# State-space mixer between two expert layers: decays computed in two pairs, one scan in front of each product, scans begun eight tiles later

## The chip, the core and the metric

The kernel runs on one core of a Trainium2 chip. A core has four compute engines, each with its own instruction queue: TensorE (PE, matrix products into PSUM), VectorE (DVE), ScalarE (ACT, functions by table) and GpSimd (POOL). SyncE (SP) issues the transfers here. Engines wait for one another through semaphores only, and each works through its queue in order. The metric is device time in microseconds, the median of three runs.

## What is computed

The input is 4 sequences of 1024 tokens of width 128. Three layers follow one another, each normalised in front and added to its input:

```python
x = x + 0.5 * ffn(layernorm(x))       # 64 experts of 88, top 8 of the best 4 groups of 8, and a shared part of 176
x = x + attn(layernorm(x))            # a selective scan
x = x + 0.5 * ffn(layernorm(x))       # the same ffn
```

The expert layer weights `silu(x @ Wg.T) * (x @ Wu.T) @ Wd.T` of every expert by its routing weight (0 for those not chosen), so it is computed densely. The middle layer's core is

```python
dA  = exp(delta[..., None] * A)                       # 128 channels x 64 states
dBx = delta[..., None] * Bm[:, :, None, :] * x[..., None]
def step(h, inputs):
    dA_t, dBx_t, C_t = inputs
    h = dA_t * h + dBx_t
    return h, jnp.einsum('bdn,bn->bd', h, C_t)
```

with delta, B and C from products of a short convolution of the input. All is in float32.

## The kernel before

**Tiles and slots.** Tokens are cut into 8 blocks of 512. A block in one of the two expert layers is a job; there are 16 (`JOBS`), the second layer's mixed in between the first's as blocks become ready. The experts' 5808 hidden rows (44 tiles of 128 routed, the rest shared) make 46 tiles, and 16 x 46 = 736 slots. In slot t TensorE makes the tile's gate and up rows (`gate_up`, three float16 products each: high by high, high by low, low by high), ScalarE takes silu of the gate rows (`silu`), VectorE multiplies by the up rows (`prod`, writes `hid`), GpSimd multiplies by the routing weights (`hidden`), and TensorE adds the tile to the job's output three slots later (`down`). Gate and up rows and every other product take turns in four PSUM banks (`RING`), so TensorE can run two tiles ahead of its readers.

**Steps.** The scan of a block has 64 states of 128 channels, cut into 16 sets of four. A set on a block is a step (`MACROS`, 128 of them), spread over the slots from `FIRST_SLOT` to `LAST_SLOT`, so that a step has four or five slots (`macro_start`, `IN_MACRO`: step, slot in the step, slots in it). A step has four parts, c = 0 to 3. TensorE spreads B for the step (`spread`), ScalarE makes four decays (`decays`, exponentials of replicated delta), VectorE multiplies the spread B by replicated delta times x (`dbx`) and runs the scan (`scan`), GpSimd multiplies by the C row (`term`), TensorE folds the four terms into the output in the step after (`add`). The decays for a step are made in the step before.

**Tables.** Silu and the exponentials are in different tables of ScalarE, so each set of exponentials stands between two table loads, in slots listed in `EXPONENTIALS`.

**Around it.** Each job needs a normalisation, logits and 27 routing operations on VectorE (`chain`), cut into pieces (`PARTS`) that `PREPARE` gives to slots; where a piece has `True`, GpSimd waits for its end before it goes on (`keep_away`). Each block of the middle layer needs a normalisation, products and a softplus (`MIXER`). After it SyncE copies delta (`m_sq`) and delta times x (`m_cent`) 32 partitions at a time to `rep`, 16 transfers each (`replicate`), and loads the C rows from DRAM (`load_c_rows`), all in one queue. Job 0 is prepared in front of slot 0, with all its routing.

Of the kernel before, what the change touches and what calls it, by code (L numbers as in the profile page):

```python
# [19 lines left out]
WAYS = 4  # L20
# [11 lines left out]
QUADS = -(-TILES // QUAD)  # L32
ROUTED_SCALE = 2.5
# [17 lines left out]
FIRST_SLOT, LAST_SLOT = 66, 664  # L51
# [9 lines left out]
for _m in range(MACROS):  # L61
    _n = macro_start(_m + 1) - macro_start(_m)
    for _s in range(_n):
# [8 lines left out]
FIRST_STEPS = (MEAN, VAR, SCALE, LOGITS, TURN, LAY)  # L72


PARTS = (((2, 0, 4, True),), ((2, 4, 13, True), (3, 13, 15, False)), ((2, 15, 18, True),),
         ((2, 18, 19, False), (3, 19, 22, True)), ((2, 22, 27, True),))
EXTRA = {"first job": 11, "first block": 54, "first decays": 63, "last job": LAST_SLOT + 11}
STARTS = sorted([*range(16, FIRST_SLOT - 10, 5), 58, 62, *map(macro_start, range(MACROS)), *range(LAST_SLOT + 11, SLOTS, 1)])
EXPONENTIALS = sorted({*map(macro_start, range(MACROS)), *EXTRA.values()})
# [6 lines left out]

for _j in range(1, NJOBS):
# [8 lines left out]
    for _start, _parts in zip([s for s in STARTS if s >= _exp + (3 if _last else 4)], PARTS):  # L96
        for _behind, *_part in _parts:
            _at = _start + _behind
            prepare_at(_at, _j, ROUTE, *_part)
# [27 lines left out]
def downs_at(slot):  # L127


    j, i = divmod(slot, TILES)  # L130
    late = {3: (), 4: (0,), 5: (1, 2)}
# [12 lines left out]
def macaron(nc, x_in, w_up, w_delta, w_b2, w_bc, w_down, vecs_in, a_log, gate_wt, gate_bias,  # L144
            weights_in, wd_in, row_of_expert_in, states_in, fold_in, eye_in, eye16_in, centre_in, out):
    ctx = ExitStack()
    with ctx:
# [64 lines left out]
        s_gate_w, s_small, s_wd = sem("gate_weights_loaded"), sem("small_loaded"), sem("wd_loaded")  # L212
# [24 lines left out]
        s_rep, s_bcst = [[sem(f"{name}{k}") for k in range(2)] for name in ("replicated", "bc_stored")]  # L237
# [75 lines left out]
        def _(sp):  # L313
# [8 lines left out]
            load(s_gate_w, (centre[:, :], centre_in), (eye[:, :], eye_in), (gate_w_sb[:, :], gate_wt), (gate_b_sb[:, :], gate_bias),  # L322
# [4 lines left out]
            load(s_wd, (wd[:, 0:half], wd_in[:, 0:half]))  # L327
            for c in range(2, QUADS):
                load_quad(c)
            load(s_wd, (wd[:, half:], wd_in[:, half:]))  # L330
# [695 lines left out]
```

## Time and profile before

| | us |
|---|---|
| three runs | 2158.41, 2161.89, 2153.18 |
| median | 2158.41 |
| the profiled execution, whole | 2156.45 |
| its span | 2154.6 |

The profile is of one execution. PE is TensorE's products, PEld its loads of weights, which overlap them. A group's row has the engine's busy time, the mean of one, and the time that the engine stood idle in front of them with what ended it. Times of a timeline count from the start of the span. An engine's busy share is over the whole span; a stretch can look quite different.

### The profile page before, as it was taken

To read this page: it belongs to the slowest core of one execution; us is meant where nothing else is said; L and a number is where in the kernel's file an instruction comes from. 1 tells how busy PE (TensorE), PEld (TensorE's weight loads), DVE (VectorE), ACT (ScalarE), POOL (GpSimd) and SP (SyncE) were. 2 spreads that over 40 slices of the span, in tenths; PEclk is the share of its full clock that TensorE was granted. 3 is DMA by queue.
4 is the path that set the end of the run, shared out by engine and by line. 5 is a ranking of instruction groups with operands and counts; after the bars stand their busy time and mean duration, and the time that the engine had idled before them with its cause. 6 is when DMAs were issued, how large, how long until landed. Compare 5 with 4: busy or idle time off the path is not lost. (4 is left out here: it accounts for less than half of the span.)

```text
span 2154.6 us, 25410 instructions
## 1 busy us (share of the span) xinstructions
PE 1959.6 (91%) x7776; PEld 811.5 (38%) x7776; DVE 1698.9 (79%) x2689; ACT 1228.5 (57%) x1803; POOL 1614.8 (75%) x1527
## 2 busy tenths in 40 slices
PE   6995999899999989899899989998999899999999
PEld 3442343333333433334333333343333333333444
DVE  5643988888789888898889879888898698997533
ACT  3433666655666556666566666565656566664322
POOL 2653887888679878887788878777888688888554
PEclk9998999999999999999999999999999999999999
DMA  6002000201021001100120002000200021000000
GB/s 230 1 1 54 20 20 20 60 20 21 24 54 25 18 17 48 41 20 20 36 53 16 20 26 58 25 15 25 59 21 20 25 59 25 20 25 15 1 6 5
DMA packets 43770, 68.58 MB, mean 32 GB/s; under 512 B 13937, under 2 KB 14833, under 8 KB 43249
## 3 DMA queue, kind: packets, MB, share of 16 engines
q1 hardware_dynamic: 43632, 66.95, 11.7%
q8 instruction: 61, 1.00, 0.2%
q14 instruction: 77, 0.62, 0.1%
HBM read 45.93 MB, written 4.19 MB: 23 GB/s over the span
## 5 line engine op out<-in xcount | busy, mean ns | idle before, releaser
L934 POOL TENSOR_TENSOR hid<-hid,rw 128x512 f32<-128x512 f32 x704 | 894.6, 1278 | 379.8 <-DVE hid L824 259.4
L645 ACT ACTIVATE silu_g<-bank 128x512 f32<-128x512 f32 x736 | 427.4, 596 | 734.4 <-PE bank L392 728.2
L392 PE MATMUL bank<-hid,wd 128*128 128x512 f32 x1472 | 766.5, 605 | 4.6 <-POOL hid L934 2.5
L824 DVE SCALAR_TENSOR_TENSOR hid<-bank,silu_g 128x512 f32<-128x512 f32 x736 | 495.3, 680 | 329.3 <-PE bank L392 187.0
L945 POOL TENSOR_TENSOR arena<-arena 128x512 f32<-128x512 f32 x512 | 652.4, 1277 | 75.8 <-DVE arena L852 52.0
L392 PE MATMUL bank<-xh,wg_high 128*128 128x512 f16 x1472 | 444.4, 384 | 67.5 <-ACT silu_g L645 60.5
L392 PE MATMUL bank<-xh,wu_high 128*128 128x512 f16 x1472 | 442.8, 383 | 64.5 <-DVE hid L824 35.8
L842 DVE TENSOR_TENSOR bank<-bank,arena 128x512 f32<-128x512 f32 x512 | 354.8, 693 | 53.3 <-PE bank L392 30.1
L638 ACT ACTIVATE arena<-arena,a_neg 128x512 f32<-128x512 f32 x512 | 327.2, 710 | 31.6 <-DMA arena<-m_cent 30.5
L852 DVE TENSOR_TENSOR_SCAN arena<-arena,carry,bank 128x512 f32<-128x512 f32 x256 | 327.7, 1280 | 9.0
L392 PEld LDWEIGHTS bank<-hid,wd 128*128 128x128 f32 x1472 | 275.1, 193 | 136.7 <-issue 34.9
L392 PEld LDWEIGHTS bank<-xh,wg_high 128*128 128x128 f16 x1472 | 132.1, 98 | 515.2 <-issue 306.1
L852 DVE TENSOR_TENSOR_SCAN arena<-arena,bank 128x512 f32<-128x512 f32 x256 | 312.4, 1220 | 9.2 <-ACT arena L638 0.5
L392 PE MATMUL bank<-xh,wu_low 128*128 128x512 f16 x736 | 281.4, 382 | 0.0
L392 PE MATMUL bank<-xh,wg_low 128*128 128x512 f16 x736 | 281.2, 382 | 0.0
L392 PEld LDWEIGHTS bank<-xh,wu_high 128*128 128x128 f16 x1472 | 129.7, 98 | 281.9 <-DVE hid L824 116.8
L687 ACT ACT_TABLE_LOAD x132 | 169.4, 1283 | 2.3
L671 ACT ACT_TABLE_LOAD x132 | 169.4, 1283 | 2.3
L392 PE MATMUL bank<-arena,fold 128*32 128x512 f32 x1024 | 137.9, 611 | 1.3 <-POOL arena L945 1.1
L392 PEld LDWEIGHTS bank<-xh,wg_low 128*128 128x128 f16 x736 | 72.6, 99 | 88.7 <-issue 3.0
L392 PEld LDWEIGHTS bank<-xh,wu_low 128*128 128x128 f16 x736 | 72.3, 98 | 87.9 <-issue 1.7
L943 POOL COPY carry<-arena 128x1 f32<-128x1 f32 x256 | 48.8, 191 | 56.8 <-DVE arena L852 53.6
(104 smaller groups left out, 839.7 us busy)
## 6 DMA issues: line engine op xcount, KB each, us to landing
arena<-bc_rows SPq DMA_DIRECT2D x512, 64.0 KB, 2.1
arena<-m_sq SPq DMA_DIRECT2D x128, 64.0 KB, 2.0
arena<-m_cent SPq DMA_DIRECT2D x128, 64.0 KB, 2.0
arena<-weights_in SPq DMA_DIRECT2D x11, 512.0 KB, 10.6
wd<-wd_in SPq DMA_DIRECT2D x2, 1472.0 KB, 12.3
bc_rows<-bc_sb SPq DMA_DIRECT2D x8, 256.0 KB, 2.1
out<-x SPq DMA_DIRECT2D x8, 256.0 KB, 2.2
x<-x_in SPq DMA_DIRECT2D x1, 1792.0 KB, 20.9
```

What stands on the lines that cost most here:

```text
L392: return pe.matmul(dst, lhsT, rhs, start=start, stop=stop)
L638: act.activation(decay[WAYS * (u % D_RING) + c], rep[n % 2][c], ACT.Exp, scale=a_neg[:, c * SETS + q:c * SETS + q + 1]).then_inc(s_dec, 1)
L645: act.activation(silu_g[:, t % S_RING * BLK:(t % S_RING + 1) * BLK], bank[:, at(("g", t)), :], ACT.Silu, scale=1.0 / WS).then_inc(s_silu, 1)
L671: act.preload_act_table_set("natural_log_exp_and_others")
L687: act.preload_act_table_set("silu_and_others")
L824: dve.scalar_tensor_tensor(hid[:, t % H_RING * BLK:(t % H_RING + 1) * BLK], bank[:, at(("u", t)), :], 1.0 / WS if i < ROUTED_TILES else 1. ...
L842: dve.tensor_tensor(INFLOW, SPREAD, rep[n % 2][WAYS + c], ALU.mult).then_inc(s_dbx, 1)
L852: dve.tensor_tensor_scan(state[WAYS * (u % U_RING) + c], decay[WAYS * (u % D_RING) + c], INFLOW, carry[:, q, c:c + 1] if n % 2 else 0.0, A ...
L934: pool.tensor_tensor(h, h, rw[:, j % 2 * BLK:(j % 2 + 1) * BLK], ALU.mult).then_inc(s_hid, 1)
L943: pool.tensor_copy(carry[:, q, c:c + 1], s[:, BLK - 1:BLK]).then_inc(s_kept, 1)
L945: pool.tensor_tensor(s, s, c_row[u % C_RING], ALU.mult).then_inc(s_term, 1)
```

## The change

Three things of the order of work change.

The routing of job 0, with its transposition and the spreading of its rows (`TURN`, `LAY`), moves from ahead of slot 0 into slots 0 to 5, in five pieces. The first down products therefore begin in slot 6 and catch up by slot 11. The halves of the later weights are made in other slots (`HIGHS`, `LOWS`), and the waits for the first tables and for `wd` are split.

`FIRST_SLOT` is 74, so that the 128 steps lie in 590 slots, 50 of them with four. The copies of delta and of delta times x have semaphores of their own, and the decays wait for the first alone.

In a step, the four decays are made as two and two, in the step's slots 0 and 2, each pair between table loads of its own. The four scans, one each, stand in front of the products of slots 0 to 3, and so do the terms in front of the hidden rows. Before, two scans stood in front of the first product, one behind it and one behind the second. Routing pieces start in slot 1 of a step and not in slot 2.

```diff
-FIRST_SLOT, LAST_SLOT = 66, 664
+FIRST_SLOT, LAST_SLOT = 74, 664
...
-FIRST_STEPS = (MEAN, VAR, SCALE, LOGITS, TURN, LAY)
+FIRST_STEPS = (MEAN, VAR, SCALE, LOGITS)
...
-PARTS = (((2, 0, 4, True),), ((2, 4, 13, True), (3, 13, 15, False)), ((2, 15, 18, True),),
+PARTS = (((1, 0, 4, True),), ((1, 4, 13, True), (3, 13, 15, False)), ((1, 15, 18, True),),
...
-EXPONENTIALS = sorted({*map(macro_start, range(MACROS)), *EXTRA.values()})
+EXPONENTIALS = sorted({*(macro_start(m) + s for m in range(MACROS) for s in (0, 2)), *EXTRA.values()})
...
+for _slot, *_part in ((0, 0, 9), (1, 9, 15), (2, 15, 18), (3, 18, 22), (4, 22, ROUTE_STEPS)):
+    prepare_at(_slot, 0, ROUTE, *_part, False)
+prepare_at(5, 0, TURN)
+prepare_at(5, 0, LAY)
...
+    if slot <= 11:
+        return {6: (0,), 7: (1,), 8: (2, 3), 9: (4,), 10: (5, 6), 11: (7, 8)}.get(slot, ())
...
             def replicate(n):
-                sp.wait_ge(s_dl, n + 1)
-                sp.wait_ge(s_dx, n + 1)
                 if n >= 2:
                     sp.wait_ge(s_scan, WAYS * SETS * (n - 1))
-                for k, src in enumerate((m_sq, m_cent)):
-                    for c in range(WAYS):
-                        for s in range(WAYS):
-                            sp.dma_start(rep[n % 2][WAYS * k + c][s * CH:(s + 1) * CH, :],
-                                         src[c * CH:(c + 1) * CH, :]).then_inc(s_rep[n % 2], 16)
+                sp.wait_ge(s_dl, n + 1)
+                for c in range(WAYS):
+                    for s in range(WAYS):
+                        sp.dma_start(rep[n % 2][c][s * CH:(s + 1) * CH, :], m_sq[c * CH:(c + 1) * CH, :])\
+                            .then_inc(s_rep[n % 2], 16)
+                sp.wait_ge(s_dx, n + 1)
+                for c in range(WAYS):
+                    for s in range(WAYS):
+                        sp.dma_start(rep[n % 2][WAYS + c][s * CH:(s + 1) * CH, :], m_cent[c * CH:(c + 1) * CH, :])\
+                            .then_inc(s_rep_x[n % 2][c], 16)
...
-            pe.wait_ge(s_gate_w, 16 * 6)
+            pe.wait_ge(s_centre, 16)
...
-                for c in range(WAYS):
+                for c in (2 * half, 2 * half + 1):
...
-                    if m is not None and s == 0 and m < MACROS - 1:
-                        decays(m + 1)
+                    if m is not None and s in (0, 2) and m < MACROS - 1:
+                        decays(m + 1, s // 2)
...
-                if m is not None and s == 0:
-                    for c in range(2):
-                        dbx(m, c)
-                        scan(m, c)
+                if m is not None and s < WAYS:
+                    dbx(m, s)
+                    scan(m, s)
                 prod(t)
-                if m is not None and s < 2:
-                    dbx(m, 2 + s)
-                    scan(m, 2 + s)
...
-                if m is not None and s == 0:
-                    term(m, 0)
-                    term(m, 1)
+                if m is not None and s < WAYS:
+                    term(m, s)
...
-                if m is not None and s in (1, 2):
-                    term(m, 1 + s)
```

Where it moves instructions, first VectorE at the start of the program. `wg_low` and `wu_low` are the low halves of the weights, `route` and `gscore` the routing's tiles, `hid` the product of a tile. Before:

```order
5 L858 SCALAR_TENSOR_TENSOR wg_low<-arena,wg_high 128x512
6 L858 SCALAR_TENSOR_TENSOR wu_low<-arena,wu_high 128x512
7 L743 TENSOR_SCALAR route<-route 128x256
8 L734 TENSOR_TENSOR route<-route,gate_b_sb 128x256
9 L734 TENSOR_TENSOR route<-route 128x128 x2
```

And after, at the same place:

```order
5 L877 SCALAR_TENSOR_TENSOR wg_low<-arena,wg_high 128x512
6 L877 SCALAR_TENSOR_TENSOR wu_low<-arena,wu_high 128x512
7 L843 SCALAR_TENSOR_TENSOR hid<-bank,silu_g 128x512
8 L762 TENSOR_SCALAR route<-route 128x256
9 L753 TENSOR_TENSOR route<-route,gate_b_sb 128x256
10 L753 TENSOR_TENSOR route<-route 128x128 x2
```

The first tile's product stands in front of the routing, and four more follow between its pieces.

Next VectorE at the first step. `bank<-bank,arena` is `dbx`, `arena<-arena,bank` is `scan`. Before, from the step's first `scan` on:

```order
123 L852 SCALAR_TENSOR_TENSOR arena<-arena,bank 128x512
124 L842 TENSOR_TENSOR bank<-bank,arena 128x512
125 L852 SCALAR_TENSOR_TENSOR arena<-arena,bank 128x512
126 L824 SCALAR_TENSOR_TENSOR hid<-bank,silu_g 128x512
127 L842 TENSOR_TENSOR bank<-bank,arena 128x512
128 L852 SCALAR_TENSOR_TENSOR arena<-arena,bank 128x512
129 L824 SCALAR_TENSOR_TENSOR hid<-bank,silu_g 128x512
130 L842 TENSOR_TENSOR bank<-bank,arena 128x512
131 L852 SCALAR_TENSOR_TENSOR arena<-arena,bank 128x512
132 L824 SCALAR_TENSOR_TENSOR hid<-bank,silu_g 128x512
```

After:

```order
133 L871 SCALAR_TENSOR_TENSOR arena<-arena,bank 128x512
134 L843 SCALAR_TENSOR_TENSOR hid<-bank,silu_g 128x512
135 L861 TENSOR_TENSOR bank<-bank,arena 128x512
136 L871 SCALAR_TENSOR_TENSOR arena<-arena,bank 128x512
137 L843 SCALAR_TENSOR_TENSOR hid<-bank,silu_g 128x512
138 L787 MATCH_REPLACE route<-route 128x64 x4
139 L861 TENSOR_TENSOR bank<-bank,arena 128x512
140 L871 SCALAR_TENSOR_TENSOR arena<-arena,bank 128x512
141 L843 SCALAR_TENSOR_TENSOR hid<-bank,silu_g 128x512
```

Scans and products now take turns; the first rows of both pieces are those of the step's first scan.

Last ScalarE at the first steps. `a_neg` marks the decays, `silu_g` the silu. Before:

```order
98 L645 ACTIVATE silu_g<-bank 128x512 x3
99 L671 ACT_TABLE_LOAD
100 L638 ACTIVATE arena<-arena,a_neg 128x512 x8
101 L687 ACT_TABLE_LOAD
102 L645 ACTIVATE silu_g<-bank 128x512 x4
103 L671 ACT_TABLE_LOAD
104 L638 ACTIVATE arena<-arena,a_neg 128x512 x4
105 L687 ACT_TABLE_LOAD
106 L645 ACTIVATE silu_g<-bank 128x512 x5
```

After:

```order
98 L666 ACTIVATE silu_g<-bank 128x512 x11
99 L689 ACT_TABLE_LOAD
100 L659 ACTIVATE arena<-arena,a_neg 128x512 x6
101 L706 ACT_TABLE_LOAD
102 L666 ACTIVATE silu_g<-bank 128x512 x2
103 L689 ACT_TABLE_LOAD
104 L659 ACTIVATE arena<-arena,a_neg 128x512 x2
105 L706 ACT_TABLE_LOAD
106 L666 ACTIVATE silu_g<-bank 128x512 x2
```

Eight more silus stand in front of the first decays, and from then on two decays between table loads in every step's slots 0 and 2.

## Rows read from the trace of the kernel before

**Rows 1.** The page, busy time and share of the span by engine

```profile
PE 1959.6 (91%) x7776; PEld 811.5 (38%) x7776; DVE 1698.9 (79%) x2689; ACT 1228.5 (57%) x1803; POOL 1614.8 (75%) x1527
```

**Rows 2.** Stretches: length, busy time by engine (instructions), PEclk, DMA share, GB/s

```profile
0.00:30.00 30.00, 9.02 (x32) 6.47 (x33) 12.85 (x55) 7.95 (x14) 1.85 (x8) 1.00 0.91 356
...
190.00:220.00 30.00, 4.52 (x12) 1.70 (x13) 8.20 (x22) 7.97 (x12) 6.65 (x7) 0.61 0.35 87
220.00:1965.00 1745.00, 1601.45 (x6406) 645.91 (x6405) 1505.53 (x2302) 1079.69 (x1555) 1409.02 (x1358) 0.99 0.12 30
```

**Rows 3.** Waits from 220 to 1965: total us, times, longest

```profile
DVE hid L824 <- ACT silu_g L645: 111.4, 123, 3.7
PE bank L392 <- ACT silu_g L645: 81.0, 58, 4.6
...
PE bank L392 <- DVE hid L824: 42.6, 70, 2.5
...
ACT xh L567 <- DVE cent L715: 36.0, 12, 5.2
...
ACT conv_x L606 <- DVE m_sq L797: 24.5, 7, 4.2
```

**Rows 4.** Timeline of ScalarE at a step: start, length, instruction, count, idle before

```profile
1102.46 1.28 ACT L671 ACT_TABLE_LOAD   x1
1103.75 2.56 ACT L638 ACTIVATE arena<-arena,a_neg 128x512 f32<-128x512 f32 x4
1106.33 1.28 ACT L687 ACT_TABLE_LOAD   x1
```

**Rows 5.** Timeline of VectorE at the start of another step

```profile
1003.92 0.70 DVE L842 TENSOR_TENSOR bank<-bank,arena 128x512 f32<-128x512 f32 x1 [0.33 <-PE bank L392]
...
1005.97 0.70 DVE L842 TENSOR_TENSOR bank<-bank,arena 128x512 f32<-128x512 f32 x1
...
1008.61 0.69 DVE L824 SCALAR_TENSOR_TENSOR hid<-bank,silu_g 128x512 f32<-128x512 f32 x1 [0.62 <-ACT silu_g L645]
```

**Rows 6.** Timeline of the program's first 31 us

```profile
5.58 2.08 PE L392 MATMUL bank<-x,centre 128*128 128x512 f32 x2 [5.58 <-DMA row_of_expert<-row_of_expert_in]
...
17.47 0.29 DVE L743 TENSOR_SCALAR route<-route 128x256 f32<-128x256 f32 x1 [1.27 <-ACT route L571]
...
28.18 0.59 PE L434 MATMUL bank<-eye,route 128*128 128x128 f16 x4 [11.17 <-DVEq L781]
...
30.17 0.60 ACT L580 ACTIVATE rw<-bank 128x512 f32<-128x512 f32 x1 [0.77 <-PE bank L392]
```

**Rows 7.** Timeline of ScalarE at the first decays

```profile
185.76 1.28 ACT L671 ACT_TABLE_LOAD   x1
210.38 5.01 ACT L638 ACTIVATE arena<-arena,a_neg 128x512 f32<-128x512 f32 x8 [23.33 <-DMA arena<-m_cent]
```

**Rows 8.** Timeline of SyncE's queue there: start, time over which they are issued

```profile
188.67 10.08 SPq L348 DMA_DIRECT2D arena<-m_sq  x16
198.79 10.09 SPq L348 DMA_DIRECT2D arena<-m_cent  x16
208.92 3.83 SPq L359 DMA_DIRECT2D arena<-bc_rows  x8
```

**Rows 9.** Timeline of TensorE before and after its longest stop

```profile
182.14 0.59 PE L392 MATMUL bank<-xh,wg_high 128*128 128x512 f16 x2
...
184.30 0.59 PE L392 MATMUL bank<-xh,wg_high 128*128 128x512 f16 x2
...
217.35 1.03 PE L392 MATMUL bank<-xh,wg_high 128*128 128x512 f16 x2 [24.65 <-ACT silu_g L645]
```

**Rows 10.** Transfers: issues, KB each, median us from issue to landing

```profile
arena<-m_sq SPq DMA_DIRECT2D x128, 64.0 KB, 2.0
```

**Rows 11.** Groups of instructions from 220 to 1965: count, busy, mean ns, idle before

```profile
L638 ACT ACTIVATE arena<-arena,a_neg 128x512 f32<-128x512 f32 x504 | 322.2, 710 | 8.3 <-DMA arena<-m_cent 7.1
```

**Rows 12.** The page, a group of GpSimd: the terms

```profile
L945 POOL TENSOR_TENSOR arena<-arena 128x512 f32<-128x512 f32 x512 | 652.4, 1277 | 75.8 <-DVE arena L852 52.0
```

More of the change, by code:

```diff
@@ L32 @@
 QUADS = -(-TILES // QUAD)
+HIGHS = {2: 2, 4: 3, 5: 4, **{QUAD * (c - 3): c for c in range(5, QUADS)}}
+LOWS = {1: 1, 5: 2, 6: 3, **{QUAD * (c - 2): c for c in range(4, QUADS)}}
 ROUTED_SCALE = 2.5
@@ L95 @@
     prepare_at(_exp + (4 if _last else 6), _j, LOGITS)
-    for _start, _parts in zip([s for s in STARTS if s >= _exp + (3 if _last else 4)], PARTS):
+    for _start, _parts in zip([s for s in STARTS if s >= _exp + (4 if _last else 5)], PARTS):
         for _behind, *_part in _parts:
-            _at = _start + _behind
+            _at = _start + (1 if _last else _behind)
             prepare_at(_at, _j, ROUTE, *_part)
@@ L211, in macaron @@
         s_x = [sem(f"x_loaded{k}") for k in range(2)]
-        s_gate_w, s_small, s_wd = sem("gate_weights_loaded"), sem("small_loaded"), sem("wd_loaded")
+        s_centre, s_gate_w, s_small = sem("centre_loaded"), sem("gate_weights_loaded"), sem("small_loaded")
+        s_wd = [sem(f"wd_loaded{k}") for k in range(2)]
         s_stage = [sem(f"stage_loaded{c}") for c in range(QUADS)]
@@ L236, in macaron @@
             "delta_ready", "dx_ready", "b_high", "b_low", "bc_ready"))
-        s_rep, s_bcst = [[sem(f"{name}{k}") for k in range(2)] for name in ("replicated", "bc_stored")]
+        s_rep, s_bcst = [[sem(f"{name}{k}") for k in range(2)] for name in ("delta_replicated", "bc_stored")]
+        s_rep_x = [[sem(f"dx_replicated{k}_{c}") for c in range(WAYS)] for k in range(2)]
         s_crow = [sem(f"c_row_loaded{k}") for k in range(C_RING)]
@@ L321, in _ @@
             load(s_x[0], (x_block(0), x_in[:, 0:BLK]))
-            load(s_gate_w, (centre[:, :], centre_in), (eye[:, :], eye_in), (gate_w_sb[:, :], gate_wt), (gate_b_sb[:, :], gate_bias),
+            load(s_centre, (centre[:, :], centre_in))
+            load(s_gate_w, (eye[:, :], eye_in), (gate_w_sb[:, :], gate_wt), (gate_b_sb[:, :], gate_bias),
                  (eye16[:, :], eye16_in), (row_of_expert[:, :], row_of_expert_in))
@@ L326, in _ @@
             half = TILES * P // 2
-            load(s_wd, (wd[:, 0:half], wd_in[:, 0:half]))
+            load(s_wd[0], (wd[:, 0:half], wd_in[:, 0:half]))
             for c in range(2, QUADS):
                 load_quad(c)
-            load(s_wd, (wd[:, half:], wd_in[:, half:]))
+            load(s_wd[1], (wd[:, half:], wd_in[:, half:]))
             load(s_x[1], (x[:, BLK:], x_in[:, BLK:]))
@@ L513, in add @@
                 i.then_inc(s_yacc, 1)
-            pe.wait_ge(s_gate_w, 16 * 6)
+            pe.wait_ge(s_centre, 16)
             pe.wait_ge(s_const, 2)
             for step in FIRST_STEPS:
+                if step == SCALE:
+                    pe.wait_ge(s_gate_w, 16 * 5)
                 prepare(0, step)
@@ L529, in _ @@
                         project(FINISH[t][0])
-                if t == 0:
-                    pe.wait_ge(s_wd, 32)
                 for d in downs_at(t):
+                    if d in (0, TILES // 2):
+                        pe.wait_ge(s_wd[d // (TILES // 2)], 16)
                     down(d)
@@ L587, in mixer_step @@
                     if n:
-                        act.wait_ge(s_rep[(n - 1) % 2], 16 * 2 * WAYS * WAYS * ((n - 1) // 2 + 1))
+                        act.wait_ge(s_rep[(n - 1) % 2], 16 * WAYS * WAYS * ((n - 1) // 2 + 1))
+                        for c in range(WAYS):
+                            act.wait_ge(s_rep_x[(n - 1) % 2][c], 16 * WAYS * ((n - 1) // 2 + 1))
                     act.activation(m_cent[:, :], bank[:, at(("m_mean", n)), :], ACT.Copy).then_inc(m_cented, 1)
@@ L629, in softplus, with decays @@
                 act.activation(m_cent[:, :], m_cent[:, :], ACT.Ln, bias=1.0).then_inc(s_sp, 1)
-            def decays(u):
+            def decays(u, half):
                 n, q = divmod(u, SETS)
                 if q == 0:
-                    act.wait_ge(s_rep[n % 2], 16 * 2 * WAYS * WAYS * (n // 2 + 1))
-                for c in range(WAYS):
+                    act.wait_ge(s_rep[n % 2], 16 * WAYS * WAYS * (n // 2 + 1))
+                for c in (2 * half, 2 * half + 1):
                     if u >= D_RING:
@@ L683, in _ @@
                         act.wait_ge(s_aneg, 2)
-                        decays(0)
-                    if m is not None and s == 0 and m < MACROS - 1:
-                        decays(m + 1)
+                        decays(0, 0)
+                        decays(0, 1)
+                    if m is not None and s in (0, 2) and m < MACROS - 1:
+                        decays(m + 1, s // 2)
                     act.preload_act_table_set("silu_and_others")
                 silu(t)
-                if t % QUAD == 0 and t // QUAD + 3 < QUADS:
-                    high_halves(t // QUAD + 3)
+                if t in HIGHS:
+                    high_halves(HIGHS[t])
                 for what in PREPARE.get(t, ()):
```

19 lines of the change are left out of this document (7 added, 12 removed).

## The prediction

> **What bounds the kernel now.** The page's busy line comes first [rows 1]: TensorE is busy for 91% of the span, VectorE for 79, GpSimd for 75, ScalarE for 57. That alone would say that only TensorE counts and that 195 us at most are to be had. The table by stretches shows where these lie [rows 2]. In the first 30 us TensorE works 9.02 us, so 21 are idle. From 190 to 220 us it works 4.52, so 25.5 are idle, and in that stretch its granted clock averages 0.61. In the 1745 us in which the scans run (220 to 1965) it works 1601.45, so 143.5 are idle. The rest of the run hardly idles. So there are three places, and the change touches all three.
>
> The waits inside the 1745 us [rows 3]: TensorE waits for ScalarE's silu 58 times, 81.0 us, and for VectorE's products (`hid`) 70 times, 42.6 us. VectorE waits 111.4 us for silu and is busy 1505.53 of the 1745 [rows 2], so it too is near its limit: two engines, each full to about nine tenths, stop each other. The reader should see that an engine which is 79% busy over the span is not free where it counts.
>
> Inside a step, ScalarE does in one go a table load, four exponentials and a table load, 1.28 + 2.56 + 1.28 = 5.1 us, in which no silu can run [rows 4]. VectorE runs two scan pairs in this time, each B product and scan 2.05 us apart (1003.92 to 1005.97), and then waits 0.62 for silu [rows 5].
>
> **Change 1: first tiles beside the first routing.** Before, TensorE ends the logits at 17.0 and stands still for 11.17 us, to 28.18, for VectorE's 27 routing operations [rows 6]. They last from 17.47 to about 28.0, 10.5 us. After, the first tile's products start as soon as the logits and the first low halves are there. The mean product no longer waits for the last small table, which ended its wait at 5.58; I take 1.7 us off everything behind it (an estimate: five transfers fewer to wait for, issued some 0.3 to 0.6 apart, as SyncE issues the others in rows 8, would be 1.5 to 3). The first tile then starts at about 15.3.
>
> The work isn't removed, though, it is interleaved. VectorE now has 10.5 of routing, five products of 0.68 and one pair of low halves, 2 x 0.7 like products of the same shape, to do before the routing weights can be turned: 15.3 us, from 17.2 (first product) to 32.5. The way from the turn to the stored weight rows was 28.18 to 30.77 [rows 6], so these stand at 35.2 instead of 30.8, and the down products begin only then. In exchange seven tiles' gate and up products (six matmuls, each pair 0.43, 1.3 us a tile) are done by 37. At 42.9, where the old kernel starts its seventh tile with three down products done, I count nine tiles and four down products: three times 1.3 and one of 0.86 ahead, 4.8. **I take -5**; ends 0 (VectorE is the bound up to slot 10) and -12.7 (all of the old 11.2 and the 1.7).
>
> **Change 2: scans eight tiles later.** ScalarE loads the table for the first decays at 185.76 and gets its data at 210.38: 23.33 us of waiting [rows 7], the longest wait of the run. The cause is SyncE's queue: 16 transfers of delta take 10.08 us to issue, 16 of delta times x 10.09, then eight of C rows 3.8, one behind the other, from 188.67, the first moment after POOL's product [rows 8]. TensorE stands 24.65 us and then starts its next tile at half clock: a pair of matmuls takes 1.03 instead of 0.59, so some 0.43 more for each of three pairs, 1.3 [rows 9]. The tile before took 2.16 (182.14 to 184.30 [rows 9]), so eight are 17.2 us. ScalarE would come to its first decays at 186 + 17 = 203; it now waits for delta alone, which has landed at 188.7 + 10.1 + 2.0 = 200.8 [rows 8, 10]. Delta times x: its first way at 203.3, its last at 211, while the four scans want them at 204, 206.5, 209 and 211. So this stall goes.
>
> What is late next is the C row. It still stands behind all 32 transfers, is issued from 208.9 and landed at about 213. In the new order POOL's first term stands in front of hidden row 74, so POOL stops from about 207 to 213, and then has four terms and four hidden rows of 1.28 [rows 12] behind it, and four small copies, some 11 us. TensorE wants hidden row 74 at the end of slot 77, at 212.3, and gets it at about 215.8. With what POOL is behind afterwards I cost this at 5.5. Sum: -24.65 - 1.3 + 5.5, **-20**; ends -28 (the C rows hidden) and -12 (POOL's arrears drag on for a step).
>
> The step count stays at 128, on 590 tiles instead of 598. If TensorE bounds the steps this costs nothing. If VectorE does, eight tiles (2.15 each) ran outside at TensorE's pace and only their products (0.68) leave the scans: 17.2 - 5.4 = 11.8. Both bound in turn: **+6**, ends 0 and 12.
>
> **Change 3: delta and its product on separate semaphores.** The other blocks' first decays waited 7.1 us for transfers in all [rows 11]. Now they wait for the first half. **-3**, ends 0 and -7.
>
> **Change 4: two half sets of exponentials, one scan per product.** ScalarE's stop at a step's start falls from 5.1 to 3.84 us; a second one of 3.84 stands in front of the third silu. ScalarE gains 125 pairs of loads, 2 x 1.283 x 125 = 321 us, and goes from 1079.7 to about 1400 of 1745 busy. Placed on a plain step, counted from the end of the silu before it: silu 0 is ready at 4.4 (before: 5.7), silu 2 at 9.35. VectorE reaches product 0 at 4.4, then adds 2.75 for each (a scan pair of 2.05 and a product of 0.7 [rows 5]): products end at 5.1, 7.9, 10.6, 13.3. Before they ended at 6.4, 9.1, 11.9, 12.6. So the first three come 1.3 earlier and the fourth 0.7 later. TensorE has two tiles of banks ahead, so it is these three that stopped it. At most 1.28 goes off each of its 58 waits for silu: 74. Against it: the spread of B for the next step waits for the fourth B product, which stood behind product 0 or 1 and now stands behind product 2. In a four-tile step (50 of the 128, before 42) TensorE is there after 9.5 us on its own clock and the fourth B product ends at 10.6: some 1.1, of which VectorE's own bound (11.0 against 9.9) would take about half anyway. 50 x 0.5 = 25 lost. POOL's routing guard moves from the third to the second tile of a step with it, at the same length. VectorE's own work is unchanged, so only its waits can shrink. **-20** of 74 - 25 = 49, since a wait taken from TensorE often returns as one of VectorE, which has 111 us of them already; ends -60 and +20.
>
> The Trainium skill (ScalarE: Activation LUTs, Rules for kernel authors) says to group functions by table set and finish one set before switching, which speaks against this part. Its section on what a table load costs gives 1.28 us for the load and 1.38 more to drain at each switch. The trace has 1.28, and the exponential starts 0.01 after the load's end [rows 4]. By the page's price the added pairs would be an estimated 5.3 us each and not 2.57; the sum goes by the trace.
>
> **Sum.** -5 - 20 + 6 - 3 - 20 = -42. The profiled execution took 2156.45 (span 2154.6), 2 us below the median of 2158.41, so **2114 us**.
>
> **The rivals.**
> (a) Change 4 brings nothing: each silu wait gone comes back at the spread or as VectorE's wait. For it: VectorE's floor and the fourth product 0.7 later. Against: 58 waits of TensorE on silu, of 1.4 us each. Then 2156.5 - 22 = 2134. Chance 0.22.
> (b) Smoothing does most of what it can: VectorE's bursts of 4.1 us in front of product 0 are what empties the banks. -60 instead of -20: 2074. Chance 0.16.
> (c) The second set of loads lies bare, and the kernel is slower. Place: the third silu of each step. ScalarE also has centring, squares, convolution and softplus, and waits in order for VectorE (36.0 us for the normed block, 24.5 for the convolution [rows 3]). Whenever one of those stands between the two sets, the tile that was its slack is gone. Price: up to 2.57 a step, 321 in all. It decides from 22 us plus the 11 of the threshold, 33 / 125 = 0.26 a step; at 0.5 a step, 62 us: 2156.5 - 22 + 62 = 2197. By the drain of the skill's page above it would be reached more easily. Chance 0.07.
> (d) The first stall only moves: the data are late still (a routing piece in slot 63 holds POOL's delta back), and 10 of the 20 us stay: 2124. Chance 0.05.
> The forecast has 0.50, with its own range of 2096 to 2131.
>
> **The chances.** A measurement here tells 0.5%, 11 us, from no change. Faster by more than that means below 2147.6: all of the forecast, (b), (d) and most of (a): 0.86. Within it: 0.08, the tail of (a) and a mild (c). Slower: 0.06. The range to hold the time 8 times in 10, with (b) and (a) taken in to near their ends: 2080 to 2144.
>
> **What would show it.** Right: the wait of the first decays for the transfer falls from 23.33 to under 3; TensorE's idle time between 190 and 220 falls to under 7 and a POOL wait for the C rows of 4 to 6 us stands there instead; first gate product at about 15; a ScalarE busy time of some 1550; TensorE's waits for silu in the steps well under 81, and a wait at the spread for VectorE's fourth B product, in the four-tile steps, of 20 to 50 us. Wrong: the mean step (13.85 us before, 1745 us over 504 / 4 = 126 sets of decays [rows 11]) not below 13.7 although a step has 4.61 tiles and not 4.67; TensorE's waits for silu now in front of a step's fifth tile; or a first stretch in which the tiles start early and slot 10 is reached no sooner.

## The result, and the profile after

The changed kernel takes 2167.21 us (median of 6, 2165.39 to 2168.49) against 2158.39 before: a ratio of 1.0042 with a 95% interval of 1.003 to 1.0055. It is 0.4% slower, 9 us, where 44 less were forecast. The profiled execution's span is 2165.6 us.

First the page's busy line and the table by stretches of the changed kernel (length; busy time of PE, PEld, DVE, ACT, POOL; PEclk; DMA share; GB/s):

```profile
PE 1971.4 (91%) x7776; PEld 825.5 (38%) x7776; DVE 1738.9 (80%) x2689; ACT 1568.7 (72%) x2059; POOL 1620.4 (75%) x1527
...
0.00:30.00 30.00, 13.78 (x44) 7.97 (x44) 10.73 (x42) 10.30 (x18) 1.85 (x8) 0.94 0.92 357
...
190.00:220.00 30.00, 26.95 (x98) 11.21 (x97) 19.35 (x55) 16.06 (x23) 17.55 (x15) 1.00 0.38 88
220.00:1965.00 1745.00, 1580.33 (x6289) 646.88 (x6290) 1527.85 (x2268) 1398.21 (x1786) 1395.06 (x1344) 0.97 0.12 30
```

Against [rows 2]: TensorE's idle time from 190 to 220 has fallen from 25.5 to 3.05 us. But in the 1745 us of scans it has risen from 143.5 to 164.7, at a granted clock of 0.97 instead of 0.99. VectorE's busy time is 40 us more over the whole span [rows 1], for the same 2689 instructions; the section on the order of scans comes back to this. ScalarE's rose by 340 to 1569, as forecast.

The waits of the changed kernel from 220 to 1965 (total us, times, longest), for [rows 3]:

```profile
DVE hid L843 <- ACT silu_g L666: 158.6, 113, 3.5
...
POOL arena L958 <- DVE arena L871: 105.7, 116, 4.9
...
PE bank L409 <- DVE hid L843: 62.4, 49, 3.6
...
PE bank L409 <- ACT silu_g L666: 52.1, 41, 5.1
```

TensorE's waits for silu fell from 81.0 to 52.1, as the shorter stop should make them. VectorE's for silu rose from 111.4 to 158.6, and TensorE's for VectorE's products from 42.6 to 62.4. A new one stands beside them, in the same view of 220 to 1920:

```profile
PE bank L409 <- DVE bank L861: 42.8, 31, 4.7
```

That is the spread of B waiting for the fourth B product.

**The start.** TensorE's timeline, for [rows 6]:

```profile
20.77 0.59 PE L409 MATMUL bank<-xh,wu_high 128*128 128x512 f16 x2
21.20 0.38 PE L409 MATMUL bank<-xh,wu_low 128*128 128x512 f16 x1
32.83 2.07 PE L409 MATMUL bank<-x,centre 128*128 128x512 f32 x2 [11.25 <-DMA x<-x_in]
34.69 1.06 PE L409 MATMUL bank<-xh,wg_high 128*128 128x512 f16 x2
...
42.32 0.38 PE L451 MATMUL bank<-eye,route 128*128 128x128 f16 x4 [2.70 <-DVEq L800]
```

The third tile is done at 21.6. Then TensorE stands 11.25 us, until 32.83, for the second transfer of x, which has the tokens of job 1. Slot 2 has job 1's centring product, as it had before; only slot 2 then came at 33.8, after the transfer had landed. The routing's turn comes at 42.3 instead of 28.2, and slot 12 starts at 61.7 us instead of 56.7. The start lost 5 us. The half-clocked pair at 34.69 (1.06) follows the stop.

**The first decays**, ScalarE, then GpSimd and SyncE, for [rows 7, 8]:

```profile
208.81 1.28 ACT L689 ACT_TABLE_LOAD   x1
210.11 3.78 ACT L659 ACTIVATE arena<-arena,a_neg 128x512 f32<-128x512 f32 x6
...
218.53 0.18 POOL L956 COPY carry<-arena 128x1 f32<-128x1 f32 x1 [7.58 <-DMA arena<-bc_rows]
...
203.39 11.38 SPq L365 DMA_DIRECT2D arena<-m_cent  x16
214.81 3.84 SPq L376 DMA_DIRECT2D arena<-bc_rows  x8
```

The decays no longer wait, and GpSimd waits 7.58 us for the C rows instead. That is where the prediction looked for the next wait, at 4 to 6 us.

### The profile page after: what moved, and what is told of

The parts are those of the page before. It is cut to its first block, busy times and chain, and to the rows that moved or that the text cites. A ratio compares the mean times of both kernels' runs of the same rounds, so it can differ in the third digit from the quotient of the medians.

```text
span 2165.6 us, 25712 instructions
## 1 busy us (share of the span) xinstructions
PE 1971.4 (91%) x7776; PEld 825.5 (38%) x7776; DVE 1738.9 (80%) x2689; ACT 1568.7 (72%) x2059; POOL 1620.4 (75%) x1527
## 3 DMA queue, kind: packets, MB, share of 16 engines
q1 hardware_dynamic: 43632, 66.95, 11.6%
## 4 chain that ended last, share of the span: by engine, by line
PE 48%; DVE 17%; ACT 16%; issue 14%; POOL 2%; DMA 1%; SPq 1%; DVEq 0%; ACTq 0%; POOLq 0%
PE bank L409 48%; DVE bank L861 5%; ACT L689 5%; DVE hid L843 4%; ACT L706 4%; DVE route L753 4%; ACT arena L659 4%; ACT silu_g L666 3%; DMA x<-x_in 1%; POOL hid L947 1%; POOL arena L958 1%; DVE arena L871 1%; SPq L329 1%; DVE route L787 0%; DVE m_sq L816 0%
## 5 line engine op out<-in xcount | busy, mean ns | idle before, releaser
L659 ACT ACTIVATE arena<-arena,a_neg 128x512 f32<-128x512 f32 x512 | 341.1, 713 | 2.7
L409 PEld LDWEIGHTS bank<-xh,wu_high 128*128 128x128 f16 x1472 | 138.3, 99 | 260.2 <-DVE hid L843 88.6
## 6 DMA issues: line engine op xcount, KB each, us to landing
arena<-weights_in SPq DMA_DIRECT2D x11, 512.0 KB, 10.8
x<-x_in SPq DMA_DIRECT2D x1, 1792.0 KB, 20.2
```

The source lines that it names most:

```text
L409: return pe.matmul(dst, lhsT, rhs, start=start, stop=stop)
L659: act.activation(decay[WAYS * (u % D_RING) + c], rep[n % 2][c], ACT.Exp, scale=a_neg[:, c * SETS + q:c * SETS + q + 1]).then_inc(s_dec, 1)
```

## Experiments

Beside the two kernels above, thirteen more ran. "After" is the changed kernel, 2167.2 us. Medians below are of four to ten runs. Times of slots are from the profiled executions: a slot starts with TensorE's gate product, and its product is VectorE's.

### The start: job 1's centring product in slot 8

```diff
-    prepare_at(_at, _j, MEAN)
+    prepare_at(8 if _j == 1 else _at, _j, MEAN)
```

> The changed kernel with one number altered: the centring product of job 1 is in slot 8 and no longer in slot 2. Theory A (the start lost because TensorE stood 11.4 us in slot 2 for the second transfer of x, which lands at about 33.5 us): the stop in slot 2 is gone, slot 12 starts 5 us or more sooner than in the changed kernel (61.7 us there, 56.7 before the change), and the time falls by 5 to 11 us, to 2157 to 2162. Rival: VectorE with its routing pieces bounds slots 0 to 6 anyway; then slot 12 starts less than 2 us sooner and the time stays within 2 us of 2167.

2155.57 us, 11.6 less than after, ratio to before 0.9977 (0.9966 to 0.9988). The stop is gone and slot 12 starts at 54.3, 7.4 us sooner. The profiled execution is 7.1 us shorter; the ten runs lie between 2148.0 and 2160.3, at granted clocks from 0.983 to 0.975, so how much of the 11.6 beyond the 7 belongs to this edit is not settled. The table by stretches for the first 30 us (TensorE's busy time is the first after the length):

```profile
0.00:30.00 30.00, 18.22 (x62) 9.35 (x62) 12.87 (x53) 14.06 (x25) 1.85 (x8) 1.00 0.91 356
```

Theory A holds; its range ended at 11. VectorE is now what the turn waits for (TensorE's timeline there):

```profile
32.88 0.59 PE L451 MATMUL bank<-eye,route 128*128 128x128 f16 x4 [3.60 <-DVEq L800]
```

The prediction had put this at 32.5. The start is then 2.4 us ahead of the kernel before at slot 12, where 5 had been taken.

### The steps, two by two

One set of decays in slot 0, all else as after:

```diff
-EXPONENTIALS = sorted({*(macro_start(m) + s for m in range(MACROS) for s in (0, 2)), *EXTRA.values()})
+EXPONENTIALS = sorted({*map(macro_start, range(MACROS)), *EXTRA.values()})
...
-                    if m is not None and s in (0, 2) and m < MACROS - 1:
-                        decays(m + 1, s // 2)
+                    if m is not None and s == 0 and m < MACROS - 1:
+                        decays(m + 1, 0)
+                        decays(m + 1, 1)
```

> The changed kernel with all four decays in slot 0 of a step again, between one pair of table loads; scans and terms stay one in front of each of four products. Theory B (the steps lost because of the second pair of loads, 321 us more of ScalarE in the third silu's way): 15 to 35 us faster than the changed kernel, 2132 to 2152, TensorE's and VectorE's waits for silu smaller. Theory C (they lost because the spread of B for the next step waits for the fourth B product, which now stands behind the third product): no faster, or slower by up to 25 us, as the silu of the first tile comes 1.28 us later; the wait at the spread stays at 40 to 50 us.

The old order of scans, terms and pieces:

```diff
-                if m is not None and s < WAYS:
-                    dbx(m, s)
-                    scan(m, s)
+                if m is not None and s == 0:
+                    for c in range(2):
+                        dbx(m, c)
+                        scan(m, c)
                 prod(t)
+                if m is not None and s < 2:
+                    dbx(m, 2 + s)
+                    scan(m, 2 + s)
```

with the terms and `PARTS` put back in the same way.

> The changed kernel with the old order of scans, terms and routing pieces in a step (two scans in front of the first product, one behind it, one behind the second; pieces from the third tile); the decays stay in two pairs. Theory C: the wait at the spread of B (43 us for VectorE's B product) is gone and the kernel is 15 to 35 us faster, 2132 to 2152. Theory B: it stays within 8 us of 2167 or gets slower, since ScalarE still has two pairs of loads a step.

Both:

> The changed kernel with both parts of a step as before the change (one set of decays, old order of scans, terms and pieces); start and first slot of the scans stay changed. Together with the two runs above it makes a table of two by two. If the steps are what lost, and the later first scans gained 20 us and the start lost 5, this run is at 2140 to 2150. If the later start of the scans brought nothing because the steps got denser, it is at 2158 to 2168.

| us | one set of decays | two pairs |
|---|---|---|
| old order | 2129.09 | 2100.36 |
| new order | 2244.00 | 2167.21 |

Theory B falls: the second pair of loads is not what costs. Theory C has only the direction right. It said at most 25 us more for one set with the new order, and it was 77. It said 2132 to 2152 for the old order with two pairs, and that kernel is 32 us below. Both old together are 11 us below the range expected. Two pairs are faster with either order, by 28.7 and by 76.8 us. The new order is what costs, 66.8 us with two pairs and 114.9 with one set. The old order with two pairs is 2.7% faster than the kernel before (0.9731, 0.9716 to 0.9745). Its waits, 220 to 1920, where after has 155.1 for the first of them:

```profile
DVE hid L843 <- ACT silu_g L666: 78.5, 78, 2.3
...
PE bank L409 <- DVE hid L843: 50.7, 63, 2.5
PE bank L409 <- ACT silu_g L666: 45.4, 43, 4.1
```

### The spread's wait taken away

```diff
+                m, s, n_slots = IN_MACRO.get(t, (None, 0, 0))
+                if m and s == 0:
+                    spread(m)
                 for d in downs_at(t):
...
-                    if s == n_slots - 1 and m < MACROS - 1:
-                        spread(m + 1)
```

> The changed kernel with the spread of B for a step moved on TensorE from the end of the last tile of the step before to behind the gate and up products of the step's own first tile, so that TensorE doesn't stand for VectorE's fourth B product; nothing else is altered. Theory C1 (this one wait, 43.2 us in the scans with the half clock that follows it, is most of the 67 us that the new order of scans costs): the wait falls to under 5 us, the half-clock time falls from 117 to 60 to 80 us, and the run is at 2110 to 2135. Rival C2 (the loss is in how the work falls on VectorE, whose products of the fourth and fifth tile come too late): the wait moves to TensorE's up products or to VectorE waiting for B, and the run stays at 2155 to 2180.

2175.74 us, 8.5 more than after. Waits, 220 to 1920:

```profile
PE bank L409 <- DVE hid L844: 99.4, 81, 3.6
DVE bank L862 <- PE bank L409: 94.6, 73, 3.3
DVE hid L844 <- ACT silu_g L667: 83.2, 76, 3.5
```

The wait at the spread is gone (0.4 us) and both neighbours grew: TensorE waits 40 us more for products than after in that view (59.4), and VectorE 84 more for the spread (10.8). Theory C1 falls, and Rival C2 has both the wait's new places and the time. VectorE's wait for silu fell by 72 while its wait for the spread rose by 84: the time it can't use mostly changed its name. The edit isn't a clean removal, though. It puts the spread right in front of the B product that needs it, so it brings a wait of its own. It shows that this way around the wait doesn't pay, not that the wait cost nothing.

### The new order taken apart

Pieces in the third tile again, else as after (`PARTS` with 2 for 1):

> The changed kernel with the routing pieces in the third tile of a step again and not in the second; scans and terms stay one in front of each of four products. Theory C3 (the pieces, 1.3 to 2.7 us each, now stand in front of two of the four scans, and those and the fourth B product are what is late): 20 to 50 us faster than the changed kernel, 2117 to 2147. Theories C1 and C2: within 12 us of 2167, as a piece in the third tile still stands in front of the fourth B product.

2154.78, 12.4 less than after: less than the 20 Theory C3 wanted, and just beyond the 12 that C1 and C2 allowed.

Old scans on VectorE, new terms and pieces:

> The changed kernel with the old order of scans on VectorE alone; the terms on GpSimd stay one in front of each of four hidden rows, and the routing pieces stay in the second tile. If VectorE's order is what costs (C1 or C2): 2100 to 2115, as with the whole old order, 2100. If the terms' place on GpSimd or the pieces' place cost, 2130 to 2167; then this run and the one before it together tell which of the two.

2134.47, 32.7 less. So VectorE's own order is 32.7 of the 66.8 where terms and pieces are new, and the place of terms and pieces the other 34.1. Starting from 2100.36, pieces in the second tile alone:

> Old order of scans and of terms with decays in two pairs (that kernel took 2100.4), and the routing pieces in the second tile of a step. It asks what the pieces' place costs by itself. Theory E (the pieces in the second tile run beside a term on GpSimd, since GpSimd's guard stands only in front of the hidden row, and both get slower: VectorE's routing took 186.5 us of busy time in the changed kernel and 155.3 with everything of a step old): 2108 to 2120, with a routing busy time over 165 us. Rival: the terms' place on GpSimd is the rest of the loss; then 2098 to 2106.

2123.57, 23.2 more. And the terms alone:

> Old order of scans on VectorE and old place of the routing pieces, decays in two pairs, and only the terms on GpSimd one in front of each of four hidden rows. Theory F (terms behind their scans by one to two tiles hold the hidden rows up behind the guard): 2108 to 2125, GpSimd's waits for VectorE's products longer than the 174 us of the kernel with old terms. Rival E: 2098 to 2106.

2111.74, 11.4 more. This is Theory F's range, and GpSimd's waits for VectorE's products rise with it, from 94.0 to 142.2 us (220 to 1920). 23.2 and 11.4 make 34.6, and the two together cost 34.1 (2134.47). With the new scans the parts don't add like this. The four kernels with new terms and two pairs make a table:

| us | pieces in the third tile | in the second |
|---|---|---|
| old scans | 2111.74 | 2134.47 |
| new scans | 2154.78 | 2167.21 |

The new scans cost 43.0 us with late pieces and 32.7 with early ones; early pieces cost 22.7 and 12.4.

Theory E, on the pieces, is 4 us too low in time and has the reason wrong: VectorE's routing is busy for 149 us with the pieces alone moved, not over 165. GpSimd's waits say more, first with the pieces alone moved, then with everything of a step old, 220 to 1920:

```profile
POOL hid L951 <- DVE route L753: 89.3, 25, 6.9
```

```profile
POOL hid L951 <- DVE route L753: 42.6, 25, 3.6
```

With a piece in the second tile, and two scans before it, the guard stops GpSimd's hidden rows for 25 such waits of 3.6 us instead of 1.7. TensorE's waits for hidden rows rise with it, from 6.7 to 12.5.

### Why one scan in front of each product costs 33 us

ScalarE and VectorE in one step of after, for [rows 4, 5]:

```profile
263.26 1.28 ACT L689 ACT_TABLE_LOAD   x1
264.56 1.33 ACT L659 ACTIVATE arena<-arena,a_neg 128x512 f32<-128x512 f32 x2
265.91 1.28 ACT L706 ACT_TABLE_LOAD   x1
267.20 1.08 ACT L666 ACTIVATE silu_g<-bank 128x512 f32<-128x512 f32 x2
```

```profile
264.37 0.70 DVE L861 TENSOR_TENSOR bank<-bank,arena 128x512 f32<-128x512 f32 x1
265.10 1.22 DVE L871 TENSOR_TENSOR_SCAN arena<-arena,bank 128x512 f32<-128x512 f32 x1
267.83 0.69 DVE L843 SCALAR_TENSOR_TENSOR hid<-bank,silu_g 128x512 f32<-128x512 f32 x1 [1.51 <-ACT silu_g L666]
```

ScalarE stops silu for 3.9 us. VectorE has one scan pair, two microseconds, to do in it, and then stands 1.51. Two scans, 4.1 us, cover 3.84; they didn't cover the 5.12 of before, and one scan covers neither. VectorE's idle time in front of the first products of all 128 steps follows this: 227 us with one set and the new order, 117 in after, 79 before the change (68 with one set and the old order), 15 with two pairs and the old order. The times of the four kernels of the table of two by two stand in the same order.

If this is the cause of the 33 us as well, silu in front of the exponentials should give it back:

```diff
+                early = any(what[1] == RSTD for what in PREPARE.get(t, ())) or any(step == LN_RSTD for _, step in steps)
+                ahead = m is not None and s in (0, 2) and not early
+                if ahead:
+                    silu(t)
...
-                silu(t)
+                if not ahead:
+                    silu(t)
```

> The changed kernel with the silu of a tile in front of the two exponentials in its slot, and not behind them, in slots 0 and 2 of a step (where no normalisation reads its variance in the slot). Scans stay one in front of each product. Theory H (the loss of the new order of scans, 33 us, is that one scan pair of 2.05 us no longer covers ScalarE's stop of 3.84 in front of the first and third silu, so VectorE stands 112 us before first products and 35 before third ones): VectorE's waits for silu fall from 159 us to under 80 and the run is at 2125 to 2150. Theory C2 (products of the fourth and fifth tile simply come too late behind the fourth scan): the waits in front of first products fall, the up products of the fifth tile and the spread wait as before, and the run stays within 12 us of 2167.

2146.30, 20.9 less than after. Over all steps VectorE's idle time in front of first products falls from 117 to 31 us, in front of second ones it rises from nothing to 68, and the sum over all products goes from 165 to 141. In the waits, 220 to 1920, where after has 155.1 and 42.8:

```profile
DVE hid L848 <- ACT silu_g L666: 133.9, 128, 2.8
...
PE bank L409 <- DVE bank L866: 44.2, 26, 5.2
```

The time is in Theory H's range. The wait itself fell only to 133.9, where under 80 was expected, and the spread's stayed, so not all 33 us are this. The trace shows a second cause. VectorE's and GpSimd's timelines of after in one routing piece:

```profile
311.68 1.28 POOL L958 TENSOR_TENSOR arena<-arena 128x512 f32<-128x512 f32 x1
311.85 1.26 DVE L762 TENSOR_SCALAR route<-route 128x256 f32<-128x256 f32 x1
```

That instruction took 0.29 alone [rows 6]. The scan of the second tile ends just before its product and the piece, so the term runs on GpSimd beside the piece, ahead of the guard. Over the 16 jobs the median of this line is 1002 ns in after and 282 with everything of a step old, and the routing's busy time in the stretch of the scans 186 us against 155. That is 31 us on an engine with little to spare. With new scans but later pieces it is 170, with old scans and new terms and pieces 151: the whole of it takes both the new scans and the early pieces.

How much is each? For the same work, from the product of slot 80 to that of slot 660, the traces give (us):

| kernel | length | VectorE idle | its routing, busy | TensorE idle | TensorE at half clock |
|---|---|---|---|---|---|
| before | 1726.6 | 239.9 | 148.1 | 141.7 | 51 |
| one set, all old | 1718.0 | 218.7 | 148.6 | 142.9 | 34 |
| two pairs, all old | 1688.5 | 188.2 | 151.0 | 114.8 | 34 |
| new terms | 1701.7 | 184.9 | 156.0 | 123.1 | 41 |
| new terms, new scans | 1739.2 | 218.2 | 167.0 | 160.5 | 72 |
| new terms, early pieces | 1725.8 | 211.2 | 146.6 | 138.9 | 61 |
| after (all new) | 1753.4 | 218.0 | 181.0 | 160.0 | 102 |
| after, silu first | 1734.6 | 216.5 | 168.2 | 157.8 | 72 |
| one set, all new | 1830.5 | 300.7 | 177.8 | 219.9 | 133 |

The rows from "two pairs, all old" to "silu first" have two pairs. A longer stretch is idle time or busy time of VectorE. Neighbouring instructions overlap a little, so the routing's own sum can grow by more than the busy time.

- **Two pairs for one set.** VectorE's idle time falls by as much as the stretch or more, 30.5 against 29.5 with the old order and 82.7 against 77.1 with the new one, and the routing hardly changes. The shorter stop shows as idle time and as nothing else.
- **New scans, late pieces.** The stretch grows by 37.5, and 33.3 of this is idle time of VectorE.
- **New scans, early pieces, as in after.** It grows by 27.6, and only 6.8 is idle time; the routing is 34.4 longer.
- **The whole new order.** It grows by 64.9: 29.8 idle time, 35.1 busy time, with the routing 30.0 longer. Part of this idle time came with the terms and pieces, before the scans moved.
- **Silu first.** It gained 18.8 here, but took only 1.5 off VectorE's idle time and 2.2 off TensorE's. The routing is 12.8 shorter, and TensorE was 31 us less at half clock. So this run has Theory H's time, but the idle time that left the first products stands elsewhere.

The uncovered stop is thus borne out for the late pieces. In the changed kernel the slower routing weighs at least as much, and no run takes the one away and leaves the other.

The same edit where two scans cover the stop (old order, pairs, centring in slot 8):

> The fastest kernel so far (old order of scans, terms and pieces, decays in two pairs, centring product of job 1 in slot 8: 2091.1) with the silu of a tile in front of its slot's exponentials. There the two scans in front of the first product already cover the stop (VectorE waits 13 us before first products and 33 before third ones). Theory H: within 6 us of 2091, faster by at most the 33 us in front of third products and rather slower, since the exponentials then hold up the second silu, behind which only one scan stands. If ScalarE's in-order stop costs anywhere else than in front of VectorE's products, it would be 2070 to 2084.

2110.27, against 2091.14 without it: 19 us slower, the way Theory H pointed and three times its bound of 6. The wait of VectorE for silu, 220 to 1920, first with silu ahead and then without:

```profile
DVE hid L848 <- ACT silu_g L666: 140.9, 105, 4.3
```

```profile
DVE hid L843 <- ACT silu_g L666: 79.0, 78, 2.3
```

The exponentials of slot 2 then hold up the silu of the fourth tile, in front of which VectorE has no scan left, and 123 us of idle time stand before fourth products, where 11 stood. A stop moved to a place without cover costs again.

### The scans' first slot

```diff
-FIRST_SLOT, LAST_SLOT = 74, 664
+FIRST_SLOT, LAST_SLOT = 66, 664
```

with the old order and two pairs.

> Old order of scans, terms and pieces with decays in two pairs (2100.4) and the first slot of the scans back at 66. Theory G (the later start saves the stop at the first decays, 24.65 us of TensorE and its half clock, less the 5 us that TensorE still waits there): 2115 to 2125, with a stop of 20 us or more in front of the first decays. Rival (eight tiles fewer for the same 128 steps cost what the stop costs): 2098 to 2106.

2143.42, 43.1 us more than with 74, and 18 above Theory G's range. The stop is back, shorter since the decays wait for delta alone:

```profile
204.17 3.78 ACT L659 ACTIVATE arena<-arena,a_neg 128x512 f32<-128x512 f32 x6 [11.85 <-DMA arena<-m_sq]
```

The rival, that the denser steps cost what the stop costs, falls. But the stop is not the whole 43. The product of slot 80 stands at 255.2 us with 66 and at 234.4 with 74: the stop and what follows it at once (TensorE stands 12.9 and 4.9 us and runs on at half clock) cost 20.8 us. From slot 80 to slot 660 the kernel with 66 then loses another 27.1 (1715.6 against 1688.5), though its steps are less dense. The first slot also shifts every later step against the jobs, and with it the slots of normalisations and routing pieces; VectorE's idle time there is 31 us more. That is a second effect of the same number, and what in it costs is open.

### A faster version

Old order, two pairs, slot 74 and the centring product in slot 8:

> Old order of scans, terms and pieces with decays in two pairs, and the centring product of job 1 in slot 8. If the two effects add, 2100.4 less the 11.6 that the later product gave: 2086 to 2091, faster than both kernels. If the start's gain is lost again in the wait for the scans' first data, whose time follows the same slots, 2094 to 2100.

2091.14 us, ratio to before 0.9701 (0.9683 to 0.9719): 3% faster than the kernel before and 3.5% faster than the changed one. The two effects add: 9.2 of the 11.6 us, 7.4 by the profiled executions. The page's busy line:

```profile
PE 1948.0 (93%) x7776; PEld 809.0 (39%) x7776; DVE 1699.7 (81%) x2689; ACT 1563.7 (75%) x2059; POOL 1616.0 (77%) x1527
```

## Why the prediction was wrong

In time it was out by 53 us and on the wrong side of no change. Nearly all the signs of being right came: no wait at the first decays, 3.05 us idle from 190 to 220, ScalarE near 1550, TensorE's waits for silu well under 81, a wait at the spread of 43. So did two of the signs of being wrong: the mean step is 13.93 us, not below 13.7, and slot 10 starts at 54.7 us against 51.5. Step by step:

**The start, -5: wrong, +5.** The step that failed counted tiles up to 42.9 us and looked at VectorE and the weights, but not at what else slots 0 to 5 issue. Job 1's centring product in slot 2 needs a transfer that lands 20.2 us after its issue, at 32.8. With tiles 14 us sooner, a transfer that was hidden was bare. With it out of the way, VectorE's chain ran as worked out (turn at 32.9), and at 42.9 TensorE had its nine tiles, but two down products and not four; 2.4 us of lead were left at slot 12. (The end of -12.7 should read -12.9 by its own terms.)

**The first scans, -20: right; density, +6: wrong sign.** The decays' wait went from 23.33 to none, and the C rows' wait came where expected, 7.6 us. Up to slot 80 the later start is worth 20.8 us by the run with slot 66, and 24 from before to 2129.1 (19.2, and the start's 5). Changes 2 and 3 together were sized at 17 and are worth 43 by the run with slot 66 (34 from before to 2129.1, with the start's 5 us added). The difference is the +6 for density: the denser steps behind slot 80 were 27 and 9 us shorter in these two comparisons, and why is open. The 3 for separate semaphores was not run by itself. (The end of -28 is 2 beyond its own terms, 24.65 and 1.3.)

**Two pairs, part of the -20: right, and larger.** By themselves 28.7 us. Rival (c), that the second loads lie bare and make the kernel slower, falls. ScalarE had some 340 us more to do, 256 loads of 1.283 most of it, and the kernel got faster with either order of scans. By the Trainium skill's rule (ScalarE: Activation LUTs, Rules for kernel authors), to finish one table set before switching, it should have lost; these runs don't agree. Here a stop of 3.84 us can be covered by two scans and one of 5.12 can't. Nor does any load here take longer than 1.283, and the exponential begins 0.02 after it, so the 1.38 us of drain that the Trainium skill has at each switch (ScalarE: Activation LUTs, What ACT_TABLE_LOAD costs) does not show.

**One scan per product, the rest of the -20: wrong, +67.** This is the term that turned the sign. The prediction's own working has VectorE reach product 0 "at 4.4", which is the time of silu. One pair less than before, B product and scan end at some 3.0 (5.7, less the wait of 0.62, less 2.05). So 1.4 us of idle time for an engine near its bound were in that line, 1.51 in the step shown above, and it was read as products "1.3 earlier". It was the silu that came earlier; the cover had become shorter still. Nor was VectorE's work unchanged, as the prediction has it: beside the terms its routing took 30 us more. By the table above, VectorE's idle time grew by 30 and its routing by 30 in the 65 us between slots 80 and 660. The spread's wait was named at 25 us and came out at 43. The working has the fourth B product end at 10.6, but that is the end of the third product; with 0.7 for the B product itself it ends at 11.3, and the same reckoning gives some 45. The run that moved the spread doesn't price this wait by itself. Rival (a) came nearest: it has the waits come back at the spread and on VectorE, but only for as much as was gained. That the guard, moved with the routing pieces, would cost nothing ("at the same length") and the terms nothing was the second miss, at 23 and 11 us alone. The terms were moved ahead of the guard and the pieces in front of two scans, and I counted neither.

**Lost as clock.** The mean granted clock is 0.983 before, 0.973 after and 0.989 with the old order and two pairs. Over the spans, twice what is missing gives the time at half clock, about 76, 117 and 48 us; before, some 24 of it lay in and behind the long stop. The kernels in which TensorE stops more often have more of it. 69 us more at half speed than with the old order lose at most 35, so part of the 67 us may be this: a price that stops carry with them, and not separately tested.

The sum of what was measured: start, first scans and denser steps, 2158.4 to 2129.1, -29.3; two pairs -28.7; new order +66.8; 2167.2.

## What to carry to other kernels

When two engines are each near nine tenths full, work out a reordering by the idle time it leaves on both and by what will run beside what, not by when the products come out. Compare the idle time of whole engines over the same work: a wait that falls in one place can stand in another. A stop of one engine needs work of at least its length in front of the wait on the other. When work is moved forward, look up every transfer and every guard that the same slots hold, also those that nobody touches. And run the parts of a change one by one: here four of them were worth -29, -34, +5 and +67.

## What the runs showed that I had not expected

A VectorE routing instruction (`route<-route` 128x256, once a job) took 1.00 to 1.26 us in ten of its 16 executions in after, each with 0.85 to 1.11 us of a GpSimd term beside it, and 0.28 where no GpSimd instruction ran beside it. Products and scans kept their 0.68 and 1.22 beside GpSimd's instructions. And doubling the number of table loads, 256 more at 1.28 us, made a kernel 28.7 us faster.
